# FFN weights turned on VectorE instead of TensorE, and a ring of four transposed z tiles

## The diff under test

W1, W2 and Wg are loaded by blocks of 32 features (20 transfers for W1 and W2 in place of 3, 4 for Wg in place of 1), so that a piece can be turned by one VectorE transpose of 32x32 blocks in SBUF. ScalarE takes the high part from there, GpSimd the low part. The turn of piece w stands one group earlier in VectorE's list than the low part of piece w did. TensorE turns no weights. The transposed z tiles get four buffers in place of two; the orders of ScalarE, VectorE and GpSimd around them are moved, and z(1) is turned into a bank of its own.

```diff
-        ZB = 4
+        ZB, ZT = 4, 4
@@ SyncE
             sp.wait_ge(s_wvo_mm, 1)
-            sp.dma_start(w1, ...).then_inc(ld["w1"], 16)
-            for dc in range(DC):
-                sp.dma_start(w2[:, dc, :, :], ...).then_inc(ld["w2"], 16)
+            for q in range(4):
+                sp.dma_start(w1_blocks[32 * q:32 * q + 32], units[:, :, 64 * q:64 * q + 64]).then_inc(ld["w1"], 16)
+            for q in range(4):
+                for t in range(ET):
+                    sp.dma_start(w2_blocks[32 * q:32 * q + 32, t],
+                                 outs[q // 2][:, t, :, 32 * (q % 2):32 * (q % 2) + 32]).then_inc(ld["w2"], 16)
@@ GpSimd
+            def weights_low(w):
+                pool.wait_ge(s_w_hi, w + 1)
+                pool.tensor_tensor(weight_dst(w, w1T_lo, w2T_lo), weight_src(w), f32(weight_dst(w, w1T_hi, w2T_hi)),
+                                   ALU.subtract).then_inc(s_w_lo, 1)
             for g in range(GROUPS):
+                if 0 < g <= W_PIECES:
+                    weights_low(g - 1)
...
             gate_hidden(0)
-            z_moments(TILES - 6, TILES - 2, 2)
             zT_low(2)
             gate_hidden(1)
             zT_low(3)
+            z_moments(TILES - 6, TILES - 2, 2)
+            zT_low(4)
             gate_hidden(2)
-            zT_low(4)
...
             for t in range(4, TILES - 2):
-                zT_low(t + 1)
+                zT_low(t + 2)
                 gate_hidden(t)
@@ TensorE
-            def transpose_weights(w):
...
             def transpose_z(t):
                 pe.wait_ge(s_z, t + 1)
                 if t == 0:
                     pe.wait_ge(s_resid, GROUPS)
                 else:
-                    pe.wait_ge(s_zT_lo, t)
+                    pe.wait_ge(s_copy, NP * GROUPS)
...
             project(1)
-            transpose_weights(0)
...
                     project(g)
-                    if g <= W_PIECES:
-                        transpose_weights(g - 1)
                     weigh(g - 2, NP - 2)
                     transpose_max(g)
@@ ScalarE
             def weights_high(w):
-                act.wait_ge(s_w_mm, w + 1)
-                act.activation(weight_dst(w, w1T_hi, w2T_hi), weight_bank(w), ACT.Copy).then_inc(s_w_hi, 1)
+                act.wait_ge(s_w_turn, w + 1)
+                act.activation(weight_dst(w, w1T_hi, w2T_hi), weight_src(w), ACT.Copy).then_inc(s_w_hi, 1)
...
             gate_of_two(1)
             normalize_z(5)
+            zT_high(3)
             hT_high(0)
-            zT_high(3)
+            normalize_z(6)
+            zT_high(4)
             gelu(2)
             gate_of_two(2)
-            normalize_z(6)
-            zT_high(4)
+            normalize_z(7)
             hT_high(1)
+            zT_high(5)
...
             def step2(u):
-                zT_high(u + 1)
+                if u + 2 < TILES:
+                    zT_high(u + 2)
                 gelu(u)
                 gate_of_two(u)
-                if u + 4 < TILES:
-                    normalize_z(u + 4)
+                if u + 5 < TILES:
+                    normalize_z(u + 5)
                 hT_high(u - 1)
@@ VectorE
-            def weights_low(w):
...
+            def turn_weights(w):
+                piece, count = (("w1", 64), ("w1", 64), ("w2", 256), ("w2", 256), ("wg", 64))[w]
+                dve.wait_ge(ld[piece], count)
+                if w >= 2:
+                    dve.wait_ge(s_w_lo, w - 1)
+                dve.transpose(weight_turned(w), weight_blocks(w)).then_inc(s_w_turn, 1)
...
             residual(1)
-            weights_low(0)
+            turn_weights(0)
             query_max(1)
             for g in range(2, GROUPS):
                 less_max(g - 1, 0)
                 less_max(g - 1, 1)
-                if 0 < g - 2 < W_PIECES:
-                    weights_low(g - 2)
+                if g - 1 < W_PIECES:
+                    turn_weights(g - 1)
...
             def step2(u):
                 route(u)
-                if u + 2 < TILES:
-                    turn_z(u + 2)
                 spread_gates(u)
                 hT_low(u - 1)
                 finish(u - 2)
+                if u + 3 < TILES:
+                    turn_z(u + 3)
```

More of the change, by code:

```diff
@@ L138, in flamingo_layer @@
         z_shift = sb("z_shift", [P, TILES])
-        w1 = w_kv[:].rearrange("p b a k -> p (b a) k")
-        w2 = w_out[:].rearrange("p b a k -> p (b a k)").rearrange("p (c e r) -> p c e r", c=DC, e=E)
-        wg = sb("wg", [E, D])
+        UB, DB = ER // 32, D // 32
+        w1_blocks = w_kv[:].rearrange("p b a k -> p (b a k)").rearrange("p (u c) -> p u c", u=UB)
+        w2_blocks = w_out[:].rearrange("p b a k -> p (b a k)").rearrange("p (t b i) -> p t b i", t=ET, b=DB)
+        wg_blocks = sb("wg_blocks", [P, DC * 32])
         bg_wide = sb("bg_wide", [P, E])
@@ L161, in reuse @@
             return (flat[:, 0:b].rearrange("p (b a n) -> p b a n", b=2, a=ET),
-                    flat[:, b:b + 2 * D].rearrange("p (b a n) -> p b a n", b=2, a=DC))
+                    flat[:, b:b + ZT * D].rearrange("p (b a n) -> p b a n", b=ZT, a=DC))
         hT_hi, zT_hi = reuse(ctxT_hi)
         hT_lo, zT_lo = reuse(ctxT_lo)
+        w_turned = (wo_c[:].rearrange("p a d -> p (a d)"), sb("w_turned", [P, DC * D])[:])
         logits = sb("logits", [P, 2, E])
@@ L186, in flamingo_layer @@
         ld = {n: sem("ld_" + n) for n in ("wq", "wk", "bq", "bk", "ctx0", "ctx0b", "ctx1", "ctx2", "wo", "wv", "bvo", "gates",
-                                          "x0", "x1", "w1", "w2", "wg")}
+                                          "x0", "x1", "w1", "w2", "wg", "bg")}
         s_ident0 = sem("ident_zero"); s_ident = sem("ident_ready")
@@ L221, in flamingo_layer @@
         s_zbn = sem("z_bn_ready"); s_zall = sem("z_statistics_ready")
-        s_w_mm = sem("ffn_weights_transposed"); s_w_hi = sem("ffn_weights_hi_ready")
+        s_wg_zero = sem("wg_blocks_zero"); s_w_turn = sem("ffn_weights_turned"); s_w_hi = sem("ffn_weights_hi_ready")
         s_w_lo = sem("ffn_weights_lo_ready")
@@ L268, in z_bank @@
         def z_bank(t):
-            return T[:, 0:D]
+            return (T, S[3])[t][:, 0:D]
         def hidden_bank(t):
@@ L287, in slot @@
         def slot(g, i):
-            return NP * g + min(max(g - 1, 0), W_PIECES) + i
+            return NP * g + i
         last_read = {}
@@ L294, in flamingo_layer @@
                 last_read[slot(g, i)] = (s_copy, NP * g + i + 1)
-            if 1 <= g <= W_PIECES:
-                last_read[slot(g, NP)] = (s_w_lo, g)
         last_read[3] = (s_vo_lo, KT - 2)
@@ L315, in zT_part @@
         def zT_part(w, t):
-            return w[:, t % 2].rearrange("p a (i b) -> p b a i", b=4)
+            return w[:, t % ZT].rearrange("p a (i b) -> p b a i", b=4)
         def chunk_of_features(w, dc):
@@ L327, in weight_part, with weight_blocks, weight_turned, weight_src @@
             return dst[:, 2 * w - 4:2 * w - 2, :].rearrange("p a d -> p (a d)")
-        def weight_bank(w):
-            bank = S[slot(w + 1, NP) % 4]
+        def weight_blocks(w):
             if w < 2:
-                return bank[:].rearrange("p (b n) -> p b n", b=2)
+                return w1_blocks.rearrange("p u (i a) -> p a u i", a=DC)[:, w]
             if w < 4:
-                return bank[:]
-            return bank[:, 0:DC * E].rearrange("p (a b n) -> p a b n", a=DC, b=2)
+                return w2_blocks[:, 2 * w - 4:2 * w - 2].rearrange("p t b i -> p (t b) i")
+            return wg_blocks[:].rearrange("p (i a) -> p a i", a=DC)
+        def weight_turned(w):
+            if w < 4:
+                return w_turned[w % 2].rearrange("p (u r) -> p u r", r=32)
+            return w_turned[0][:, 0:DC * 32].rearrange("p (a r) -> p a r", a=DC)
+        def weight_src(w):
+            if w < 2:
+                return w_turned[w].rearrange("p (b n) -> p b n", b=2)
+            if w < 4:
+                return w_turned[w % 2]
+            return weight_turned(w)[:, :, 0:E].rearrange("p a (b n) -> p a b n", b=2)
         def weight_dst(w, w1_dst, w2_dst):
@@ L376, in _ @@
                 sp.dma_start(X[:, n:2 * n], x_rows[:, n:2 * n]).then_inc(ld["x1"], 16)
-                sp.dma_start(wg[:], Wg).then_inc(ld["wg"], 16)
-                sp.dma_start(bg_wide[:], row(bg).to_broadcast([P, E])).then_inc(ld["wg"], 16)
+                sp.wait_ge(s_wg_zero, 1)
+                for q in range(4):
+                    sp.dma_start(wg_blocks[32 * q:32 * q + E, :], Wg[:, 64 * q:64 * q + 64]).then_inc(ld["wg"], 16)
+                sp.dma_start(bg_wide[:], row(bg).to_broadcast([P, E])).then_inc(ld["bg"], 16)
             def write_x(g):
@@ L396, in _ @@
             sp.wait_ge(s_wvo_mm, 1)
-            sp.dma_start(w1, W1.rearrange("e r d -> (e r) d").rearrange("(a p) d -> p a d", p=P)
-                         ).then_inc(ld["w1"], 16)
-            for dc in range(DC):
-                sp.dma_start(w2[:, dc, :, :], W2[:, dc * P:(dc + 1) * P, :].rearrange("e p r -> p e r")
```

(68 more changed lines are left out.)

## What the kernel has to compute

```python
x = x + tanh(g_xattn) * xattn(layernorm(x), ctx)      # (xn + softmax(q k^T / 16) v) @ Wo.T + bo
x = x + tanh(g_ffn)   * ffn(layernorm(x))

def ffn(z, Wg, bg, W1, W2):                           # Wg 8x256, W1 8x64x256, W2 8x256x64
    top_gates, top_idx = top_k(z @ Wg.T + bg, 2)
    top_gates = softmax(top_gates)
    h = gelu(einsum('nd,erd->enr', z, W1))
    eout = 2.0 * einsum('enr,edr->ned', h, W2)
    return sum over the two of top_gates * eout[chosen]
```

## Baseline

| | |
|---|---|
| time, median of 3 runs | 261.63 us (261.24 to 262.62) |
| the profiled execution: its time, its span | 261.86 us, 260.0 us |
| busy: PE / DVE / ACT / POOL | 253.0 / 195.0 / 159.2 / 121.8 us |
| PE idle by the waits view, all lines | 4.0 us |
| granted TensorE clock | full in every slice |
| TensorE weight transposes (lines 773, 779, 784) | 8 + 8 + 2 instructions |
| POOL low part of a 128x512 piece (line 491) | 1217 ns, 28 + 28 times |
| DVE low part of a weight piece from PSUM (line 1405) | 679 ns (W2 pieces) |

### Its profile

How to read it: one execution, slowest core, us unless ns; L and a number is a source line. 1 busy time by engine, 2 the same in 40 slices (tenths; PEclk the granted TensorE clock), 3 DMA queues, 4 the chain that set the end, 5 groups by cost and what they waited for, 6 DMA issues and landing times.

```text
span 260.0 us, 5665 instructions
## 1 busy us (share of the span) xinstructions
PE 253.0 (97%) x2044; PEld 247.5 (95%) x2044; DVE 195.0 (75%) x472; ACT 159.2 (61%) x335; POOL 121.8 (47%) x162
## 2 busy tenths in 40 slices
PE   7899999999999999999999999999999999999995
PEld 6799999999999999999999999999999989999995
DVE  0887597897986886887788588668586586887774
ACT  3564645897685585595674574555595465776541
POOL 1021020373583385377179157238587466554541
PEclk9999999999999999999999999999999999999999
DMA  6870600003021003003003000000041124343312
GB/s 174 282 306 10 152 4 0 24 10 83 10 42 43 10 17 66 13 1 84 10 0 83 10 3 0 3 10 1 3 110 44 24 58 120 110 117 105 105 42 81
DMA packets 29300, 15.40 MB, mean 59 GB/s; under 512 B 21893, under 2 KB 27608, under 8 KB 29016
## 3 DMA queue, kind: packets, MB, share of 16 engines
q1 hardware_dynamic: 28728, 15.04, 20.5%
q10 hardware_dynamic: 544, 0.00, 0.1%
HBM read 9.13 MB, written 5.24 MB: 55 GB/s over the span
## 4 chain that ended last, share of the span: by engine, by line
PE 76%; DVE 5%; POOL 5%; DMA 4%; ACT 4%; issue 3%; SPq 1%; ACTq 0%; POOLq 0%; DVEq 0%
PE S L567 13%; PE S L569 13%; PE S L568 13%; PE A L567 8%; PE A L569 8%; PE A L568 8%; POOL pT_lo L491 3%; DMA ctx_nat<-in_ctx 3%; DVE max_parts L1349 2%; DMA ctx_nat<-z_scratch 2%; ACT ctx_nat L1127 1%; PE B L852 1%; PE T L567 1%; PE T L569 1%; PE T L568 1%
## 5 line engine op out<-in xcount | busy, mean ns | idle before, releaser
L567 PE MATMUL S<-xnT_hi,KQ_hi 128*128 128x256 f32 (+1 forms) x208 | 59.0, 284 | 0.0
L569 PE MATMUL S<-xnT_hi,KQ_lo 128*128 128x256 f32 (+1 forms) x208 | 58.3, 280 | 0.0
L568 PE MATMUL S<-xnT_lo,KQ_hi 128*128 128x256 f32 (+1 forms) x208 | 58.1, 279 | 0.0
L567 PE MATMUL A<-VO_hi,pT_hi 128*128 128x258 f32 x192 | 55.4, 288 | 0.0
L569 PE MATMUL A<-VO_hi,pT_lo 128*128 128x258 f32 x192 | 54.4, 283 | 0.0
L491 POOL TENSOR_TENSOR pT_lo<-ctx_nat,pT_hi 128x512 fp32r<-128x512 f32 (+1 forms) x28 | 33.7, 1217 | 44.0 <-ACT pT_hi L1071 43.9
L568 PE MATMUL A<-VO_lo,pT_hi 128*128 128x258 f32 x192 | 54.3, 283 | 0.0
L491 POOL TENSOR_TENSOR pT_lo<-sT_odd,pT_hi 128x512 fp32r<-128x512 f32 (+1 forms) x28 | 33.8, 1220 | 30.7 <-ACT pT_hi L1071 30.7
L567 PEld LDWEIGHTS S<-xnT_hi,KQ_hi 128*128 128x128 f32 (+1 forms) x208 | 38.3, 184 | 0.6 <-issue 0.5
L568 PEld LDWEIGHTS S<-xnT_lo,KQ_hi 128*128 128x128 f32 (+1 forms) x208 | 38.3, 184 | 0.0
L569 PEld LDWEIGHTS S<-xnT_hi,KQ_lo 128*128 128x128 f32 (+1 forms) x208 | 38.2, 184 | 0.0
(11 more groups left out here) (206 smaller groups left out, 666.9 us busy)
## 6 DMA issues: line engine op xcount, KB each, us to landing
X<-in_x SPq DMA_DIRECT2D x2, 1024.0 KB, 10.6
z_scratch<-ctx_nat SPq DMA_DIRECT2D x14, 128.0 KB, 2.0
ctx_nat<-z_scratch SPq DMA_DIRECT2D x14, 128.0 KB, 2.2
out<-X SPq DMA_DIRECT2D x7, 256.0 KB, 2.4
x_scratch<-xn SPq DMA_DIRECT2D x10, 128.0 KB, 2.6
wq<-x_scratch SPq DMA_DIRECT2D x5, 256.0 KB, 2.7
ctx_nat<-in_ctx SPq DMA_DIRECT2D x2, 512.0 KB, 5.6
ctx_nat<-in_ctx SPq DMA_DIRECT2D x2, 256.0 KB, 3.8
```

The source lines that it names most:

```text
L567: pe.matmul(dst, lhs_hi, rhs_hi, start=first, stop=False)
L568: pe.matmul(dst, lhs_hi, rhs_lo, start=False, stop=False)
L569: return pe.matmul(dst, lhs_lo, rhs_hi, start=False, stop=last)
```

## Expected

TensorE, busy 97% of the span, was taken to bound the kernel. Gains of 0.5 us (weights), 0.3 (z(1) bank) and 1.2 (z further ahead) summed to 2.0 us, giving 259.6 us, range 257.8 to 261.5.

## Measured

Change in run time: +0.61%.

The changed kernel takes 263.38 us (263.29 to 263.60, six runs) against 261.66 us of the kernel before in the same sitting: 1.0061 of its time, 95% interval 1.0045 to 1.0078. The profiled execution took 263.37 us, its span is 261.6 us. The forecast was 259.6 us, and faster.

The account below looks back on a forecast made before the run.

Parts of the forecast that it names:

- The 1.2 us from z further ahead: FFN: with z(6) normalized before `gelu(2)` and turns three tiles ahead, most of TensorE's 1.3 us losses go, gaining 1.2 us.
- The loss that was to be won back: FFN: TensorE loses some 1.3 us in all while VectorE's `turn_z(5)` awaits the read of z(5), and at like places.
- like amounts: FFN: TensorE losses near 215 and 231 us, taken to be like the 0.7 us before 209.81.
- turning the weights costs TensorE about 2.2 us: Attention: 18 transposes leave TensorE; four cost about 0.46 us, five pieces some 2.2 us.
- most of it would not reach the end: Behind four of five pieces TensorE needs the folded maximum; groups 3 to 5 yield 0.1 to 0.2 us each, group 2 nothing.
- 0.5 us for the weights in all: Attention: total gain from taking the weight transposes off TensorE, first piece and groups 2 to 5 together, 0.5 us.
- the first piece together with group 2: Attention: first piece yields up to 0.46 us, but VectorE's extra turn of about 0.72 us in group 2 leaves 0.1.
- z(1) in its own bank, 0.3 us: Second half: turning z(1) into its own bank removes a TensorE wait of 0.32 us, counted as 0.3.
- The way to slower that was named: GpSimd's low part and the extra turn delay weighing 0.7 us in four groups, 2.8 us: 262.4, or 263 without z gain; slower 0.09.

## Afterwards

### Why the prediction was wrong

The forecast was 259.6 us and a gain; the changed kernel took 263.38 us, 0.6% more than before. The main cause of the loss is an order on VectorE. In the FFN step the change put the turn of z tile u+3 behind `finish(u - 2)`, the addition of an FFN product to x. ScalarE takes the high part of that tile ahead of its next gelu. So gelu, gate, the hidden tile's low part, finish, turn, the z tile's high part and the next gelu became a loop of two engines, 3.71 us per tile, while the kernel before took 3.50 over the same tiles (hidden tiles 6 to 11). With that one turn moved back behind `route`, where the two experts are picked, the period fell to 3.48 us and the time from 263.38 to 261.53 us, the kernel before being at 261.59 there. The z part alone, with the weights turned as before, took 263.50 us; the weights part alone 261.73.

- The 1.2 us from z further ahead, "turns three tiles ahead": this is the step that failed. From hidden tile 3 to tile 14 the change lost 2.1 us in place of winning 1.2. The reasoning looked at what the turns no longer wait for, the DMA, and not at what now waits behind the turns' new place. Of the 2.1 us, 1.6 were lost from tile 5 on, in the loop, and 0.5 between tiles 3 and 5, which stayed when the loop was opened.
- The loss that was to be won back, "about 0.7 us" before `up(4)` and "like amounts" at two other places, "some 1.3 us", was also read too large. By the starts of TensorE's instructions the hole before `up(4)` was 0.45 us and the others about 0.3 each. The first did go, but hidden tile 3 came no earlier for it: TensorE waited 0.77 us for its gating.
- Even with the loop opened, the gain did not come through: at the FFN's start two tiny VectorE instructions were held by GpSimd's low part of a z tile, 0.90 and 0.50 us in place of 0.21 and 0.14, and TensorE waited 0.77 and 0.69 us for what stands behind them. With GpSimd's gating put ahead of its low parts as well, one of these waits went and the kernel took 261.20 us against 261.84, 0.9974 of the time of before.
- That turning the weights costs TensorE about 2.2 us (2.1 by the prediction's own price, for 18 transposes), and that most of it would not reach the end: this mechanism was as forecast. The 18 transposes went, and TensorE waited for the folded maximum instead, 2.1 us in five groups where it had waited 0.5 in two. Groups 3 to 5 together won 0.25 us by the starts of the turned maxima.
- 0.5 us for the weights in all: measured nothing. The mis-sized term is the first piece together with group 2, put at a gain of 0.1: from the turn of the maximum of group 0 to that of group 1 the change won 0.41 us, and from there to group 2, where VectorE has an extra turn of 0.70 us, it lost 0.54. With the turns of the later pieces moved one group later the weights part did win about 0.2%, 261.20 us against 261.84.
- z(1) in its own bank, 0.3 us: right in place and sign. From the turn of the last maximum to the turn of z(1) TensorE took 8.61 us in place of 9.09, about 0.5 less, and 8.61 to 8.64 in each kernel that has this part.
- The way to slower that was named, GpSimd's low parts of the weights and the extra turn delaying the weighing, did not bring the loss: the weights part alone was level with before (1.0004). Its sum was off too: 2.8 us lost and 0.5 won from 261.6 gives 263.9 us with the z gain lost, not 263.

### What to carry to other kernels

When work is moved later in one engine's list, look up who waits for it and where that waiter stands in its own list: if something the moved work stands behind depends on the waiter's later instructions, the two lists have become a loop, and its length can be estimated from the rows by adding up the starts along it, and compared with the time per tile that the kernel takes now (here 3.71 against 3.50 us). A period that was the same tile after tile, with the bounding engine idle a little in each, was the sign of it here. The engine named as releaser was only the last link; ScalarE, idle 1.50 us each tile before one and the same instruction, showed where to cut. Instructions taken off a busy engine pay only as far as what that engine waits for next is ready early enough. That slack is read first, and so is what the engine that takes the work over does in that same group.

### What the runs showed of the hardware

A VectorE instruction that reads two small tensors in SBUF was held up by GpSimd's subtraction of two 128x256 tensors in SBUF, which takes 0.88 us: 128x2 elements took 0.90 us and 128x1 took 0.50 us in the changed kernel, each ending within 0.01 us of GpSimd's instruction. The first took 0.21 us when GpSimd's was moved away, and the second takes 0.14 us elsewhere. In that same step VectorE's subtraction from PSUM and its 32x32 transpose of one SBUF tensor ran beside GpSimd's gating in 0.65 and 0.44 us, no longer than alone. The Trainium skill, page "SBUF — State Buffer", section "Who interferes with whom", states that a VectorE instruction with two SBUF inputs contends with a GpSimd instruction that reads SBUF; the trace agrees, with the ends at 210.87 and 210.86 us. The Trainium skill states on the same page, section "SBUF: two separate sides", that whichever of the two starts first holds the shared port pair for its whole instruction. At 213 us the trace agrees, as GpSimd had started at 212.58 and VectorE at 212.97; at 210 us the two starts are 0.01 us apart, so the order can't be told.

The 20 weight transfers took SyncE's queue from 24.50 to 35.57 us to issue. No delay is seen behind them: the queue's next transfer was issued at 46.46 us, in the kernel before at 46.37.
